# Graph attention layers: the order of two mask operations, TensorE's items without loops, and one stage in place of three

### Which function is being tuned?

```python
feat = (h @ W).reshape(N, H, D)                       # H = 4 heads, D = 64
el, er = sum(feat * al[None], -1), sum(feat * ar[None], -1)
e = leaky_relu(el[src] + er[dst], 0.2)
ex = exp(e - segment_max(e, dst)[dst])
out = segment_sum(ex / den[dst] * feat[src], dst)     # den = segment_sum(ex, dst)
if residual: out = out + h                            # g0, g1
h = relu(out)                                         # g3: no relu, a bias instead
x = x + h                                             # behind g2 and behind g3
```

### What was edited?

In `attend` the second mask of a unit follows its own first mask, with the small step between; TensorE's items are written out, without loops; `cols` and `er` belong to a `Columns` object made ahead, and their first loads are issued in the stage before; the ReLU goes into the accumulating step. `project`, `attention_terms` and `weighted_features` become one block, `gat_terms`: all blocks are transposed first, in pairs; er and el come from products of 8 columns each, and the 256 feature columns from products behind these, read by VectorE straight from PSUM. The bias of g3 is added by VectorE. `project` loses its `attention` argument.

```diff
 attend, VectorE:
-            for u in range(ITEMS * NU + 1):
+            for u in range(ITEMS * NU):
                 n, q = divmod(u, NU)
-                if n < ITEMS:
-                    positive(n, q)
-                if u >= 1:
-                    negative(*divmod(u - 1, NU))
...
+                positive(n, q)
+                if n >= 1:
+                    {4: add_middle, 5: add_low, 6: scale}.get(q, lambda n: None)(n - 1)
+                if n >= 2:
+                    {0: both, 1: invert, 2: divide, 3: add}.get(q, lambda n: None)(n - 2)
+                negative(n, q)
...
-                    step.add(dve.tensor_tensor(h[:, rows, at], total[:, 0:nblk, 0:D], h[:, rows, at], ALU.add))
+                    step.add(dve.scalar_tensor_tensor(h[:, rows, at], h[:, rows, at], 0.0, total[:, 0:nblk, 0:D], ALU.max, ALU.add))
+                else:
+                    step.add(dve.scalar_tensor_tensor(last_x[:, rows, at], total[:, 0:nblk, 0:D], 0.0, last_x[:, rows, at], ALU.max, ALU.add))
 attend, TensorE:
-            with pe.Fori(0, WIDE) as i:
...
+            for n in range(ITEMS):
+                k, nblk = n % H, WIDTHS[n // H]
 gat_terms, SP:
+            sync.dma_start(w[:, :, 0:256], weights.rearrange("(k p) n -> p k n", p=P)).then_inc(w_in, 16)
...
+            for g in range(len(GROUPS)):
+                columns.load_cols(sync, g, 0)
             sync.wait_ge(er_copied, 1)
             sync.dma_start(er_rows, er_t[0:NB * H, :]).then_inc(er_out, 16)
             sync.wait_ge(er_out, 16)
+            columns.load_er(sync, 0)
+            columns.load_er(sync, 1)
 gat_terms, TensorE (PAIRS: 13 pairs of blocks, BEHIND = 8):
+            for m in range(len(PAIRS) + BEHIND):
+                if m < len(PAIRS):
...
+                            last = pe.transpose(ps_o[:, 1, at:at + P], h[:, b, k * P:(k + 1) * P], ident[:])
+                if m >= BEHIND:
+                    if m == BEHIND:
+                        pe.wait_ge(w_ready, 2)
+                    pe.wait_ge(turn_copied, m - BEHIND + 1)
...
+                            last = pe.matmul(ps_e[:, b * 2 * H:(b + 1) * 2 * H], turned[:, b, k * P:(k + 1) * P], w[:, k, 256:full],
+                                             start=(k == 0), stop=(k == 1))
+            last.then_inc(terms_made, 1)
+            for b in range(NB):
+                if b >= 10 and b % 5 == 0:
+                    pe.wait_ge(scaled, 2 * (b // 5 - 1))
+                for k in range(2):
+                    last = pe.matmul(ps_o[:, b // 5 % 2, b % 5 * 256:(b % 5 + 1) * 256], turned[:, b, k * P:(k + 1) * P], w[:, k, 0:256], start=(k == 0), stop=(k == 1))
+                if b % 5 == 4:
+                    last.then_inc(features_made, 1)
+                if b == 4:
+                    pe.wait_ge(terms_copied, 1)
+                    pe.transpose(ps_e[0:NB * H, 256:256 + P], er.rearrange("p b h -> p (b h)"), ident[:]).then_inc(er_turned, 1)
 gat_terms, ScalarE (first and last):
+                act.activation(turned[:, pair[0]:pair[-1] + 1, :].rearrange("p b f -> p (b f)"),
+                               ps_o[:, 1, m % 3 * 512:m % 3 * 512 + 256 * len(pair)], ACT.Relu).then_inc(turn_copied, 1)
...
+            act.activation(first_sign[:], elb[:, 0, 0:1], ACT.Sigmoid).then_inc(sign_loaded, 1)
 gat_terms, VectorE (weights and bias, terms as before, then ten of these; `rest_of` works in place):
+                dve.wait_ge(features_made, g + 1)
+                dve.wait_ge(exps, side + 1)
+                if n >= 3:
+                    dve.wait_ge(lo_done, n - 2)
+                dve.tensor_tensor(whole[:, n % 3, :, :, 0:D].rearrange("p b h d -> p (b h) d"),
+                                  ps_o[:, g % 2, 0:5 * 256].rearrange("p (n d) -> p n d", d=D),
```

More of the change, by code:

```diff
@@ L193, with project @@
 UN = 4
-def project(nc, tag, h, kk, weights, width, out, ident, stacked=None, loaded=None, attention=None, shared=None,
+def project(nc, tag, h, kk, weights, width, out, ident, stacked=None, loaded=None, shared=None,
             added=False, biased=None, records=None):
-    full = width + (2 * H if attention or shared is not None else 0)
+    full = width + (2 * H if shared is not None else 0)
     with ExitStack() as ctx:
@@ L1219, with gat_terms @@
 assert set(WIDTHS[:WIDE]) == {WIDTHS[0]} and set(WIDTHS[WIDE:]) == {WIDTHS[WIDE]}
-def attention_terms(nc, tag, ident, t, er_rows):
+def gat_terms(nc, tag, h, weights, att_src, att_dst, t, parts, er_rows, columns, ident, x=None, bias=None):
+    full = 256 + 2 * H
     with ExitStack() as ctx:
         s = Scope(nc, ctx, tag)
+        turned = s.sb("turned", [P, NB, 256], F32)
+        w = s.sb("w", [P, 2, full], F32)
+        whole = s.sb("whole", [P, 3, 5, H, DW], F32)
+        spare = whole[:].rearrange("p a b h d -> p (a b h d)")
+        vectors = spare[:, 0:512].rearrange("p (v n) -> p v n", v=2)
+        products = spare[:, 512:1536].rearrange("p (v k n) -> p v k n", v=2, k=2)
+        bias_all = s.sb("bias_all", [P, 1, 256], F32) if x is not None else None
         ext = s.sb("ext", [P, 12], F32)
@@ L1270, in _ @@
             act.activation(vs[:, :, :, 1], z2[:].rearrange("p b h -> p h b"), ACT.Exp).then_inc(exps, 1)
+            for n in range(11):
+                if n < 10:
+                    act.wait_ge(scaled, n + 1)
+                    act.wait_ge(column_set, n + 1)
+                    act.copy(part(n, 0), whole[:, n % 3]).then_inc(hi_done, 1)
+                if n >= 1:
+                    act.wait_ge(rest_done, n)
+                    act.copy(part(n - 1, 1), whole[:, (n - 1) % 3]).then_inc(mid_done, 1)
             act.wait_ge(exps, 4)
+            act.activation(first_sign[:], elb[:, 0, 0:1], ACT.Sigmoid).then_inc(sign_loaded, 1)
+            act.wait_ge(sign_loaded, 1)
         @block.vector
@@ L1304, in _ @@
             assert step.n == Z2V
[L1305 to L1323, removed]
@@ L1324, in column @@
             def column(n):
                 g, side = items[n]
[L1326 to L1331, removed]
-                                  spread(w[:, b, :].rearrange("p b h -> p (b h)"), 5 * H, D), ALU.mult).then_inc(scaled, 1)
@@ L1583, in gat_layer @@
         parts = s.sb("parts", [P, NB, 2, H, HW], BF16)
-        with ExitStack() as inner:
-            feat = h if x is not None else inner.enter_context(nc.sbuf_tensor(tag + "_feat", [P, NB, 256], F32))
-            project(nc, tag + "p", h, 2, weights, 256, feat, ident, attention=(att_dst, att_src, t["er_el"]),
-                    biased=(x, bias) if x is not None else None)
-            attention_terms(nc, tag + "t", ident, t, er_rows)
-            weighted_features(nc, tag + "w", feat, t, parts)
-        attend(nc, tag + "a", table, t, parts, er_rows, h, ident, residual, x, last_x)
+        columns = Columns(s, table, er_rows)
+        gat_terms(nc, tag + "t", h, weights, att_src, att_dst, t, parts, er_rows, columns, ident, x, bias)
+        attend(nc, tag + "a", columns, t, parts, h, ident, residual, x, last_x)
 def program(nc, a, out):
```

172 lines of the change are left out of this document (86 added, 86 removed).

### What does the profiler show before the change?

The page is one execution under the profiler, slowest core; times in us unless marked ns, Lnnn a source line. Parts: engine busy times, 40 slices in busy tenths (PEclk is TensorE's granted clock), DMA queues, the critical chain, the costliest instruction groups (busy, mean ns, idle before and its releaser), DMA issues. The chain is left out here.

```text
span 4545.7 us, 75516 instructions
## 1 busy us (share of the span) xinstructions
PE 2685.0 (59%) x26874; PEld 2340.9 (51%) x26874; DVE 3300.6 (73%) x5736; ACT 2467.8 (54%) x4691; POOL 1503.4 (33%) x1226
## 2 busy tenths in 40 slices
PE   1222222058810566663499874889848888639997
PEld 1112111034410334343499874878838888538887
DVE  5999665044310677776899987879978889679997
ACT  1223221020011444442699976879948889569997
POOL 2778888866667777760000000000000000100000
PEclk9999999989955666667699997999979999869999
DMA  7223222246301222220121111121102121012111
GB/s 276 33 33 49 33 33 0 0 114 164 90 19 26 51 49 51 49 42 6 39 74 42 56 34 39 45 69 36 56 5 75 44 64 56 10 39 72 43 56 59
DMA packets 330176, 242.37 MB, mean 53 GB/s; under 512 B 86728, under 2 KB 318410, under 8 KB 328906
## 3 DMA queue, kind: packets, MB, share of 16 engines
q1 hardware_dynamic: 243060, 185.47, 14.0%
q0 software_dynamic: 82304, 29.95, 6.9%
q10 hardware_dynamic: 4566, 23.91, 1.3%
HBM read 211.56 MB, written 27.68 MB: 53 GB/s over the span
## 5 line engine op out<-in xcount | busy, mean ns | idle before, releaser
L442 POOL DMA_INDIRECT table<-adj_value,adj_cell x392 | 622.0, 1587 | 219.8 <-issue 217.3
L1432 PE MATMUL g1a_ps<-g_parts,g1a_pos 128*128 128x195 bf16 x2500 | 438.8, 250 | 117.1 <-DVE g1a_side L1544 116.2
L955 POOL DMA_INDIRECT l_row<-node_rows,l_rec x416 | 461.7, 1110 | 133.0 <-issue 126.2
L1432 PE MATMUL g2a_ps<-g_parts,g2a_pos 128*128 128x195 bf16 x2500 | 434.7, 249 | 112.4 <-DVE g2a_side L1544 112.3
L1432 PE MATMUL g3a_ps<-g_parts,g3a_pos 128*128 128x195 bf16 x2500 | 431.7, 248 | 106.8 <-DVE g3a_side L1544 105.7
L1432 PE MATMUL g0a_ps<-g_parts,g0a_pos 128*128 128x195 bf16 x2500 | 431.5, 248 | 106.1 <-DVE g0a_side L1544 105.2
L673 DVE TENSOR_SCALAR_CACHE_REDUCE adj_same<-adj_rows,adj_key 128x1792 bf16<-128x1792 f32 (+1 forms) x392 | 448.7, 1209 | 60.1 <-DMA adj_rows<-key_rows 49.4
L498 PE MATMUL adj_ps<-adj_pair,adj_same 128*128 128x2 bf16 x2940 | 132.7, 165 | 573.6 <-DVE adj_same L673 508.8
L969 PE MATMUL l_ps<-l_value,l_hot 128*128 128x260 f32 x832 | 350.1, 584 | 179.9 <-issue 94.6
L1459 ACT ACTIVATE g1a_side<-g1a_er,g_elb 128x512 f16<-128x512 f32 (+1 forms) x700 | 407.8, 663 | 75.1 <-PE g1a_ps L1434 70.7
L1434 PE MATMUL g1a_ps<-g_parts,g1a_side 128*128 128x195 bf16 x2500 | 438.6, 250 | 6.5 <-issue 6.5
(11 more groups left out here) (382 smaller groups left out, 6422.1 us busy)
## 6 DMA issues: line engine op xcount, KB each, us to landing
gcn_cols<-table SPq DMA_DIRECT2D x24, 1600.0 KB, 8.4
adj_rows<-key_rows SPq DMA_DIRECT2D x28, 896.0 KB
table<-zeros ACTq DMA_DIRECT2D x8, 2512.5 KB, 27.1
g0a_cols<-table SPq DMA_DIRECT2D x8, 1024.0 KB, 5.4
g1a_cols<-table SPq DMA_DIRECT2D x8, 1024.0 KB, 5.4
g2a_cols<-table SPq DMA_DIRECT2D x8, 1024.0 KB, 5.9
g3a_cols<-table SPq DMA_DIRECT2D x8, 1024.0 KB, 5.4
l_row<-node_rows,l_rec POOLq DMA_INDIRECT x416, 2.6
```

The costliest lines, as they stand in the source:

```text
L442: pool.indirect_dma_start(out=table.rearrange("(w o) -> w o", o=1), out_offset=bass.IndirectOffsetOnAxis(cell[:, u, k:k + 1], 0), in_=valu ...
L955: pool.indirect_dma_start(out=row[:, u, k, :], out_offset=None, in_=node_rows, in_offset=bass.IndirectOffsetOnAxis(rec[:, j, 0:1].bitcast( ...
L1432: pe.matmul(bank[:, 0:HW], pos[:, slot, b - b0, j * P:(j + 1) * P], parts[:, b, 0, k, :], start=(b == 0), stop=False, skip_group_check=True)
```

### What were the times without the change?

| | |
|---|---|
| median of three runs | 4540.14 us |
| profiled execution | 4547.51 us, span 4545.7 us |
| granted TensorE clock, mean | 0.878 |
| VectorE, TensorE, ScalarE, GpSimd busy | 73%, 59%, 54%, 33% of the span |
| g1: projection and what goes before it (2704 to 2745) | 41 us, TensorE busy 30.47, VectorE 17.98 |
| g1: `attend` from TensorE's first product (2807 to 3319) | 512 us, VectorE busy 445.25, TensorE 444.97, ScalarE 431.94 |

### What did the forecast say?

Attention items were taken as latency-bound by a ring through four mask slots. Savings of 90 + 48 + 50 + 28 + 13 = 229 us from 4547.5, with the median 7.4 lower, gave 4311 us; range 4268 to 4390.

### Did it help?

New time over old: 0.950, so faster.

The changed kernel takes 4312.97 us in the median of four runs (4311.09 to 4317.29), the kernel before 4540.37 beside it: a ratio of 0.950, 95% interval 0.948 to 0.951. The profiled execution took 4311.1 us, its span is 4309.3, against 4545.7 before: 236 us less. The forecast was 4311; the total came out so, its parts didn't.

The account below looks back on a forecast made before the run.

Parts of the forecast that it names:

- Parts 1 and 2: Attention items: second mask behind its own first saves 90 us; TensorE's items written out, without loop turns, saves 48 us.
- Floors: 17.66 wide, 13.91 narrow: Attention items can't go below the fullest engine's busy time, 17.66 us wide and 13.91 narrow; 17.8 and 14.05 assumed.
- The price of the own wait, 0.12: VectorE waiting for its directly preceding operation costs 0.12 us, 0.8 an item if no small step covers it.
- straight code starves TensorE: Rival: written-out items bring 10.3 us stalls after every four items, 28 in all, giving 4599 us; chance 0.05.
- Part 3: Projection, terms and weighted features as one stage in front of attention: saves 50 us over four layers.
- I take 0.11: Front stage: each 8-column product costs 0.11 us, like a transpose at the high clock; 11 us for 100.
- T + 22: Front stage of g1: the small products end 22 us after the first transposes (T); ends T + 15 and T + 32.
- T + 31.4: Front stage of g1: first weighted product starts 31.4 us after the first transposes (T), against T + 42.4 before.
- The second rival: Front stage: small products run at the low clock, 0.21 us each, first features at 0.44; 50 us, 4361; chance 0.17.
- should they delay the vectors by 1 or 2 us, the transposes hide most: Front stage: if early column loads on SP's queue delay the vectors 1 or 2 us, transposes mostly cover it.
- Part 4: Start of the attention block: first masks at once, since columns and er are already loaded; saves 28 us in four layers.
- Part 5: ReLU passes at the layers' ends go, replaced by additions within the items; saves 13 us.

Follow-up runs that it names:

- e_b_attend: Kernel before with only the attention block's edits (second mask behind its own first, TensorE's items written out), front stages unchanged: 4354.14 us, ratio 0.960.
- e_feat_first: Changed kernel with the first five blocks' 20 feature products ahead of the small term products, er transpose directly after the terms: 4284.54 us, ratio 0.943.
- e_late_loads: Changed kernel with the first loads of columns and er rows issued at the attention block's start again: 4317.98 us, ratio 0.952.
- e_wide_terms: Changed kernel with each small term product 128 columns wide instead of 8, same count of products: 4267.15 us, ratio 0.940.
- e_all5: Changed kernel with later column loads, first feature products ahead of terms, er transpose right behind terms, four weighted-product buffers, 128-column term products: 4251.42 us, ratio 0.937.

### Why was the prediction right, and where it wasn't?

**Parts 1 and 2 were too small**: 138 was forecast, 184 came with both alone (e_b_attend). Taking back the order costs 135 against the 90 of part 1, taking back the written-out items 41 against 48. The step that failed is "Floors: 17.66 wide, 13.91 narrow" (VectorE's and ScalarE's busy times): a busy time read between waits counts the ends, some 0.08 us each, that an operation behind would have covered, and the items went below it, to 17.4 and 13.7. The price of the own wait, 0.12, was right, and so was that the small step covers it. That straight code starves TensorE didn't come: g1's wide items stay at 17.3 to 17.5. The additions of g2 cost nothing beside g0's floor, which had one, as forecast (420.1 and 420.0); but they aren't free any more, since VectorE now sets the item: without them g2 takes 417.9 (e_b_attend). g3 is the slower layer, by 3 us.

**Part 3 was too large**, 50 against 13.6: the step "I take 0.11" for a small product failed, and with it T + 22 and T + 31.4. Measured are 0.213 us, T + 33 and T + 41.9 in g1. The second rival came true in its main term, and the error was its "Against", that TensorE hardly idles: in g1 of the changed kernel the clock fell as a wait of 2.3 us ended, but e_feat_first has no such wait, and among its small products the clock falls all the same. At the high clock a small product does take the 0.11 (0.112 between close pairs), and one of 128 columns takes no more. Why the clock falls among products of 8 columns and not of 128 isn't shown. The smaller miss is the weights at T + 9.4: "should they delay the vectors by 1 or 2 us, the transposes hide most" failed, since TensorE waited 2.3 us. The 6.4 us for the first features (6.29) and the gone wait for POOL in g0 and g3 held; the own waits among the weighted products cost 36.2 - 34.9 = 1.3 us a layer, not 0.8. Why POOL was late in these two before wasn't tried.

**Part 4** held: 6.0 us from the end of the weighted features (2739.1) to the first mask product, 6.3 forecast. Of its 27.5 us some 20 are the early loads' (e_late_loads); the order alone shortens this stretch by 7 (e_b_attend, 10.7 to 11.4 us a layer, where it was 12.5 to 13.2). **Part 5** held.

So it was luck that 4311 came out: two errors of opposite sign, 41 too little in the attention block and 37 too much in the front stage, nearly cancel. What the prediction had right is where the time lay and what each edit would do to it; two prices were wrong, the floor of an item and a small product.

### What carries over to other kernels?

Busy time read from a stretch with waits is no floor: allow for the ends that its operations will hide once they no longer wait. An operation that waits for the one directly ahead on VectorE lost 0.12 us here, and an independent step between hid it. Where a chain hangs on many small matmuls, read the granted clock of that stretch first; here wider products, with results nobody uses, made the kernel 46 us faster.

### What did the runs show of the hardware that was not expected?

In a run of fp32 products of 8 columns TensorE fell to 1.2 GHz although they followed without a gap (e_feat_first): 0.213 us each, and 0.112 while the clock was still high. With 128 columns each it came back to 2.4 GHz behind a wait (e_wide_terms) and stayed there where nothing waited (e_all5, 1.00). With three DMAs of some 1 MB issued behind the small loads on SP's queue, the last of these landed 5.9 us after its issue in g1, and 4.1 without them. A turn of TensorE's loop cost 7 to 10 us at some turns and less than 1 at others, and which ones are hit changed between two kernels with the same loop.
